# Attention and mixture-of-experts block: one scatter per choice with destination and weight in the row, scattered early, and causal zeros written by GpSimd

### Which function is being tuned?

```python
xn = _layernorm(x)                       # x: 16 x 512 x 256
q, k = rope(xn @ Wq.T, xn @ Wk.T)        # 16 heads of 16
scores = einsum('bqhd,bkhd->bhqk', q, k) / 4
attn = softmax(where(causal, -inf, scores))
a = einsum('bhqk,bkhd->bqhd', attn, v) @ Wo.T
...
scores = softmax(flat @ router_w.T + router_bias)        # 8192 tokens, 32 experts
topk_scores, topk_idx = top_k(scores, 4);  topk_scores /= topk_scores.sum(-1)
h = silu(einsum('nd,ehd->neh', flat, gate_w)) * einsum('nd,ehd->neh', flat, up_w)
sel = take_along_axis(einsum('neh,edh->ned', h, down_w), topk_idx)
f = (sel * topk_scores).sum(1) + (silu(flat @ sgate_w.T) * (flat @ sup_w.T)) @ sdown_w.T
return x + a + f
```

### What does the change do?

The second score pass makes no mask product; instead GpSimd writes zeros over the exponentials above the diagonal (`zero`), and the value products wait for that. A row of `values` has 258 words: the normed row, the destination and the weight. ScalarE copies each token tile four times into a tile of two slots (`copy` takes one tile at a time), VectorE writes destination and weight into it in two halves (`rank_c`, `ent2`), and one scatter per choice replaces two; `table` with its first fill and its loads by block is gone. The scatters stand early in the order of a batch. A region is one block shorter; what runs over it goes to spare blocks at the end, for which VectorE has new operations in the last batch (`moves`) and in the plan of the blocks. `last_steps`, which puts the fill behind the last scatter of the last batch, is as it was.

```diff
-REGION = TOKENS
+ROW = D + 2
+REGION = TOKENS - P
+RB = REGION // P
 NBLOCK = TOKENS * TOPK // P + E
-TABLE = E * REGION + P
-N_CONSTS, N_EARLY, N_IDENT = 24, 22, 4
+BLANK = E * RB + TOPK
+N_CONSTS, N_EARLY, N_IDENT = 21, 19, 4
...
 ORDER = [
-    ("rankC",), ("gate", 0), ("placeV",), ("s1", 0, 0), ("gth", 0), ("up", 0), ("s1", 0, 1), ("copy",), ("s1", 0, 2),
-    ("gate", 1), ("s1", 0, 3), ("s1", 0, 4), ("gth", 1), ("scat", 0), ("up", 1), ("lnA",), ("gate", 2), ("s1", 0, 5),
-    ("negsplit", 0), ("gth", 2), ("scat", 1), ("s1", 1, 0), ("up", 2), ("s1", 1, 1), ("negT", 0), ("gate", 3),
-    ("lnB",), ("lnC",), ("gth", 3), ("up", 3), ("s2", 0, 0), ("s2", 0, 1), ("s2", 0, 2), ("s1", 1, 2), ("xT", 0),
...
+    ("rankC",), ("gate", 0), ("placeV",), ("copy", 0), ("scat", 0), ("s1", 0, 0), ("gth", 0), ("up", 0), ("s1", 0, 1),
+    ("copy", 1), ("scat", 1), ("s1", 0, 2), ("gate", 1), ("s1", 0, 3), ("s1", 0, 4), ("gth", 1), ("up", 1), ("lnA",),
+    ("gate", 2), ("s1", 0, 5), ("negsplit", 0), ("gth", 2), ("s1", 1, 0), ("up", 2), ("s1", 1, 1), ("copy", 2),
+    ("ent2",), ("negT", 0), ("scat", 2), ("copy", 3), ("scat", 3), ("gate", 3), ("lnB",), ("lnC",), ("gth", 3), ("up", 3), ("s2", 0, 0), ("s2", 0, 1), ("zero", 0, 0), ("s2", 0, 2), ("s1", 1, 2), ("xT", 0),
...
-    ("scat", 2), ("s2", 2, 4), ("negT", 3), ("av", 2, 0), ("av", 2, 1), ("av", 2, 2), ("av", 2, 3), ("s2", 3, 0),
-    ("scat", 3), ("s2", 3, 1), ("avT", 2), ("stack", 0), ("s2", 3, 2), ("s2", 3, 3), ("rank",), ("s2", 3, 4),
...
+    ("s2", 2, 4), ("zero", 2, 2), ("negT", 3), ("av", 2, 0), ("av", 2, 1), ("av", 2, 2), ("av", 2, 3), ("s2", 3, 0),
...
-    values = nc.dram_tensor("values", (E * REGION, D), F32, kind="Internal").ap()
+    values = nc.dram_tensor("values", ((BLANK + 1) * P, ROW), F32, kind="Internal").ap()
     sum_dram = nc.dram_tensor("sum_dram", (TOKENS, D), F32, kind="Internal").ap()
-    table = nc.dram_tensor("table", (TABLE, 2), I32, kind="Internal").ap()
...
+        xs = in_gu([P, 2, TOPK, ROW])
...
             def scatter(b, step, env):
                 t = step[1]
-                pool.wait_ge(xs_ready, NT * b + NT)
-                pool.wait_ge(slots, b + 1)
+                pool.wait_ge(xs_ready, NT * b + t + 1)
+                pool.wait_ge(slots, 2 * b + 1 + t // 2)
                 hold(pool, passed_pool)
-                for k in range(TOPK * t, TOPK * (t + 1)):
-                    pool.indirect_dma_start(table[:, :], bass.IndirectOffsetOnAxis(ap=slot[:, k:k + 1], axis=0),
-                                            entry[:, k, :], None).then_inc(scattered, 16)
+                for j in range(TOPK):
+                    k = TOPK * t + j
                     pool.indirect_dma_start(values[:, :], bass.IndirectOffsetOnAxis(ap=slot[:, k:k + 1], axis=0),
-                                            xs[:, k // TOPK, :], None).then_inc(scattered, 16)
+                                            xs[:, t % 2, j, :], None).then_inc(scattered[t % 2], 16)
+            def zero(b, step, env):
+                _, g, i = step
+                u0, nu, step_, cnt = [(0, 2, SEQ, 1), (2, 2, 3 * P, 2), (4, 1, 2 * P, 2)][i]
+                pool.wait_ge(S["probs"], done("probs", b, NU2 * g + u0 + nu - 1))
+                hold(pool, passed_pool)
+                at = probs[g % 2][:, u0:u0 + nu, :].rearrange("p u n -> p (u n)")
+                if cnt == 2 and step_ == 2 * P:
+                    views = [at.rearrange("p (w n) -> p w n", n=2 * P)[:, :, 0:P]]
+                else:
+                    views = [at.rearrange("p (w n) -> p w n", n=SEQ)[:, :, lo:lo + P] for lo in range(0, SEQ, 3 * P)[:cnt]]
+                for view in views:
+                    ins = pool.affine_select(out=view, in_=view, compare_op=ALU.is_ge, fill=0.0, base=0,
+                                             pattern=[[0, 4 if nu > 1 or step_ == 2 * P else 2], [1, P]], channel_multiplier=-1)
+                ins.then_inc(zeroed, 1)
             def fill(b, step, env):
                 pool.wait_ge(fill_ready, 1)
                 for e in range(E):
                     pool.indirect_dma_start(values[:, :], bass.IndirectOffsetOnAxis(ap=fill_row[:, e:e + 1], axis=0),
-                                            zeros[:, :], None, bounds_check=E * REGION - 1, oob_is_err=False
+                                            pad_row[:, :], None, bounds_check=BLANK * P - 1, oob_is_err=False
                                             ).then_inc(filled, 16)
...
+                t = step[1]
                 act.wait_ge(xn_ready, NT * (b + 1))
-                act.wait_ge(scattered, SCATTERS * b)
-                for t in range(NT):
-                    nc.scalar.activation(xs[:, t, :], xn[:, t, :], ACT.Copy).then_inc(xs_ready, 1)
+                act.wait_ge(scattered[t % 2], SCATTERS * b + 16 * TOPK * (t // 2))
+                nc.scalar.activation(xs[:, t % 2, :, 0:D], xn[:, t:t + 1, :].broadcast_to([P, TOPK, D]), ACT.Copy
+                                     ).then_inc(xs_ready, 1)
...
+            def weights_of(half):
+                t = slice(2 * half, 2 * half + 2)
+                return nc.vector.tensor_tensor(
+                    xs[:, :, :, D + 1], pr4[:, t, :],
+                    zs[:, 3, t].rearrange("p (t o) -> p t o", o=1).broadcast_to([P, 2, TOPK]), ALU.mult)
+            def rows_of(half):
+                return nc.vector.tensor_copy(
+                    xs[:, :, :, D].bitcast(I32),
+                    dest_f[:, 2 * TOPK * half:2 * TOPK * (half + 1)].rearrange("p (t j) -> p t j", t=2))
+            def moves():
+                late(nc.vector.tensor_scalar(is_over[:], counts[:], float(REGION), None, ALU.is_gt))
+                late(nc.vector.tensor_copy(over[:, 0, LEAD:], is_over[:]))
+                for k in range(5):
+                    late(nc.vector.tensor_tensor(over[:, (k + 1) % 2, LEAD:], over[:, k % 2, LEAD:],
+                                                 over[:, k % 2, LEAD - (1 << k):LEAD + E - (1 << k)], ALU.add))
+                late(nc.vector.tensor_tensor(moved[:], over[:, 1, LEAD:], is_over[:], ALU.subtract))
+                late(nc.vector.tensor_scalar(moved[:], moved[:], float(P), float(E * REGION - REGION), ALU.mult, ALU.add))
+                late(nc.vector.tensor_tensor(moved[:], moved[:], region[:], ALU.subtract))
+                late(nc.vector.tensor_scalar(is_over[:], is_over[:], 0.5, float(SKIP), ALU.is_lt, ALU.mult))
+                late(nc.vector.tensor_tensor(moved[:], moved[:], is_over[:], ALU.add))
+                def bc(a):
+                    return a.rearrange("p (o e) -> p o e", o=1).broadcast_to([P, NT, E])
+                late(nc.vector.tensor_tensor(lg[:], pos[:], bc(region[:]), ALU.subtract))
+                late(nc.vector.scalar_tensor_tensor(out=lg[:], in0=lg[:], scalar=float(REGION), in1=bc(moved[:]),
+                                                    op0=ALU.is_ge, op1=ALU.mult))
+                late(nc.vector.tensor_tensor(pos[:], pos[:], lg[:], ALU.add))
             def rank_c(b, step, env):
                 dve.wait_ge(S["ranked"], b + 1)
-                dve.wait_ge(scattered, SCATTERS * b)
-                nc.vector.tensor_tensor(
-                    entry[:, :, 1].bitcast(F32).rearrange("p (t j) -> p t j", t=NT), pr4[:],
-                    zs[:, 3, :].rearrange("p (t o) -> p t o", o=1).broadcast_to([P, NT, TOPK]), ALU.mult)
+                if isinstance(b, int) and b == BATCH - 1:
+                    moves()
+                for s in range(2):
+                    dve.wait_ge(scattered[s], SCATTERS * b)
+                weights_of(0)
                 for t in range(NT):
                     ins = nc.vector.tensor_tensor(onehot[:, t, :, :], onehot[:, t, :, :],
                                                   pos[:, t:t + 1, :].broadcast_to([P, TOPK, E]), ALU.mult)
                 back.link(b, ins)
                 back.link(b, nc.vector.tensor_reduce(slotf[:], onehot[:].rearrange("p t j e -> p (t j) e"), AX.X,
                                                      ALU.add))
-                back.link(b, nc.vector.tensor_copy(entry[:, :, 0], dest_f[:]))
+                back.link(b, rows_of(0))
+                nc.vector.tensor_copy(slot[:], slotf[:]).then_inc(slots, 1)
+            def ent2(b, step, env):
+                for s in range(2):
+                    dve.wait_ge(scattered[s], SCATTERS * b + 16 * TOPK)
+                back.link(b, rows_of(1))
                 back.link(b, nc.vector.tensor_scalar(dest_f[:], dest_f[:], float(SEQ * TOPK), None, ALU.add))
-                nc.vector.tensor_copy(slot[:], slotf[:]).then_inc(slots, 1)
+                weights_of(1).then_inc(slots, 1)
             def fill_rows(b, step, env):
-                nc.vector.tensor_scalar(fill_f[:, 0, :], counts[:], row_p[:, 0:1], None, ALU.add).then_inc(fill_chain, 1)
-                dve.wait_ge(fill_chain, 1)
-                nc.vector.tensor_scalar(fill_f[:, 1, :], fill_f[:, 0, :], float(REGION), float(SKIP), ALU.is_ge,
```

(87 more changed lines are left out.)

53 lines of the change are left out of this document (24 added, 29 removed), and 12 rows, old and new, of the table ORDER.

### Where does the old version spend its time?

How to read it: one execution, slowest core, us unless ns; L and a number is a source line. 1 busy time by engine, 2 the same in 40 slices (tenths; PEclk the granted TensorE clock), 3 DMA queues, 4 the chain that set the end, 5 groups by cost and what they waited for, 6 DMA issues and landing times. The chain is left out here.

```text
span 2108.2 us, 41196 instructions
## 1 busy us (share of the span) xinstructions
PE 1826.7 (87%) x10415; PEld 1101.5 (52%) x10416; DVE 1377.7 (65%) x3411; ACT 760.2 (36%) x1667; POOL 998.8 (47%) x993
## 2 busy tenths in 40 slices
PE   5898999999999999998999999996999999999300
PEld 2354554545545455454554545543788888888300
DVE  6667767676676766867767666662566666666487
ACT  2334333242333433334233342331444444444200
POOL 5455445453444644555445453474455555555200
PEclk8999999899998999999999899986999999999755
DMA  7261551515416154151550514456555555556399
GB/s 138 74 124 37 103 81 50 123 37 102 77 55 115 36 111 85 47 125 36 100 104 30 123 40 96 83 178 211 144 169 169 167 177 172 170 169 180 135 350 322
DMA packets 217741, 255.29 MB, mean 121 GB/s; under 512 B 74421, under 2 KB 166334, under 8 KB 217536
## 3 DMA queue, kind: packets, MB, share of 16 engines
q1 hardware_dynamic: 160000, 161.90, 33.9%
q0 software_dynamic: 35840, 71.63, 10.6%
q10 hardware_dynamic: 21824, 20.98, 3.2%
HBM read 112.54 MB, written 94.64 MB: 98 GB/s over the span
## 5 line engine op out<-in xcount | busy, mean ns | idle before, releaser
L715 DVE TENSOR_REDUCE neg<-ps_u 128x2 f32<-128x768 f32 (+3 forms) x384 | 391.8, 1043 | 162.3 <-PE ps_u L935 158.1
L494 POOL DMA_INDIRECT table<-entry,slot x256 | 255.4, 998 | 366.5 <-ACT xs L578 266.6
L1204 POOL DMA_INDIRECT y_dram<-yb,ent x288 | 283.4, 984 | 223.3 <-issue 171.0
L496 POOL DMA_INDIRECT values<-xs,slot x256 | 248.5, 971 | 83.3 <-issue 83.3
L915 PE MATMUL ps_g<-we_gu 128*128 128x512 f32 x512 | 243.6, 609 | 0.0
L600 ACT ACTIVATE we_d<-ps_u 128x1024 f32<-128x1024 f32 x160 | 161.7, 1022 | 158.9 <-PE ps_u L973 158.9
L600 ACT ACTIVATE probs<-ps_u 128x1024 f32<-128x1024 f32 x160 | 158.9, 1021 | 161.3 <-PE ps_u L973 161.0
L931 PE MATMUL ps_u<-k_st,q_st 48*128 48x128 f32 (+3 forms) x1024 | 187.8, 404 | 31.3 <-DVE neg L715 21.0
L962 PE MATMUL ps_u<-q_st,k_st 50*128 50x512 f32 (+3 forms) x1024 | 173.8, 399 | 42.7 <-DVE neg L715 13.4
L481 POOL TENSOR_TENSOR we_d<-we_d 128x512 f32<-128x512 f32 x64 | 81.3, 1270 | 224.1 <-DVE we_d L685 221.3
L931 PEld LDWEIGHTS ps_u<-k_st,q_st 48*128 48x128 f32 x1024 | 89.0, 191 | 171.5 <-issue 73.5
(11 more groups left out here) (157 smaller groups left out, 3032.6 us busy)
## 6 DMA issues: line engine op xcount, KB each, us to landing
xg<-values SPq DMA_DIRECT2D x288, 128.0 KB
ys<-y_dram SPq DMA_DIRECT2D x64, 512.0 KB, 5.5
q_st<-we_gu SPq DMA_DIRECT2D x192, 128.0 KB, 8.0
k_st<-we_gu SPq DMA_DIRECT2D x192, 128.0 KB, 9.8
we_gu<-x SPq DMA_DIRECT2D x16, 512.0 KB, 7.2
xres<-x SPq DMA_DIRECT2D x16, 512.0 KB, 6.7
sum_dram<-osum SPq DMA_DIRECT2D x16, 512.0 KB, 6.0
we_gu<-wgu_e ACTq DMA_DIRECT2D x16, 512.0 KB
```

The costliest lines, as they stand in the source:

```text
L494: pool.indirect_dma_start(table[:, :], bass.IndirectOffsetOnAxis(ap=slot[:, k:k + 1], axis=0), entry[:, k, :], None).then_inc(scattered, 16)
L496: pool.indirect_dma_start(values[:, :], bass.IndirectOffsetOnAxis(ap=slot[:, k:k + 1], axis=0), xs[:, k // TOPK, :], None).then_inc(scatte ...
L715: nc.vector.tensor_reduce(neg[:, g % 2, i, :, k0:k0 + nk], ps[:, :, 0:nk * n].rearrange("p a (k n) -> p a k n", n=n), AX.X, ALU.max, negat ...
L1204: pool.indirect_dma_start(y_dram[:, :], bass.IndirectOffsetOnAxis(ap=ent[k][:, 0:1], axis=0), yb[k][:, :], None, bounds_check=TOKENS * TOP ...
```

### What were the times without the change?

| | before |
|---|---|
| time, median of 3 runs (lowest to highest) | 2096.66 us (2095.11 to 2102.94) |
| profiled execution: its time, its span | 2110.08 us, 2108.2 us |
| busy over the span: TensorE, VectorE, GpSimd, ScalarE | 87%, 65%, 47%, 36% |
| 700 to 1050 us (attention, about four batches): TensorE, VectorE, GpSimd, ScalarE busy | 327.93, 247.24, 169.64, 131.25 us of 350 |
| the same stretch: granted clock of TensorE, share of the DMA engines | 0.97, 0.38 |
| 1460 to 1470 us (between the stages): TensorE, GpSimd busy | 1.91, 0.67 us of 10 |
| 1500 to 1950 us (expert blocks): TensorE, GpSimd busy | 439.93, 260.73 us of 450 |
| mask products of the second pass (L973), whole run | 122.6 us in 640 matmuls |
| scatters into `table` (L494) and `values` (L496), whole run | 255.4 and 248.5 us in 256 each |

### What happened to the run time?

New time over old: 1.0758, so slower.

The kernel became slower: 2254.29 us, median of 9 runs (2251.4 to 2260.94), beside 2095.53 us for the kernel before in the same comparison (10 runs). The ratio is 1.0758, with a 95% interval of 1.0736 to 1.0779. The profiled execution spans 2258.9 us, 150.7 us more than before; that of the kernel before was 14.6 us slower than its median, so what the traces show of the loss may be up to 1 us a batch too small.

What follows compares the result with a forecast made beforehand. The prediction took TensorE to set the pace in the attention stage and to bound the expert blocks; 2097 - 56 (mask products) + 27 (fill stall) + 6 (VectorE) = 2074 us. It predicted 2072 us, range 2030 to 2104.

Steps and rivals of the forecast that it cites:

- those for exponentials: Second-pass units in a row: TensorE will wait for ScalarE's exponentials, 1.02 us a unit, so 3.5 of 5 us are kept.
- the one for the zeros: Value products in mid-run: waiting for GpSimd's zeroing costs nothing, as other work stands ahead of each reader.
- The mask products: Second score pass: removing them frees 5 us a batch, 3.5 us kept, 56 us in 16 batches.
- The work: Mask products of the second score pass: about 7.5 us a batch, of which 5 us come free since matmul records overlap.
- some of what is freed is kept: Attention stage: 3.5 us a batch kept of the 5 us freed, 1 us in the worst case.
- The zeroing: GpSimd's 16 selects a batch, 14 us: free in the middle of the run, not in the last batch.
- GpSimd's time: One select on four times the elements, estimated at 0.9 us from 294 ns for 128x128.
- The last batch: 32 fills, 40 us, ahead of the zeroing stall TensorE some 35 us; 27 us charged, plus 6 us for VectorE.
- VectorE's operations: End of the run: VectorE's added operations cost 6 us.
- One step had no working: Last batch: ranking ends near 1369 us, fill begins near 1404 after four groups of four scatters at about 1.3 us.
- The strongest way to the other side: Attention stage: TensorE waits for exponentials, keeps 1 us a batch; stall costs 35 us: 2122 us; chance of slower 0.13.
- The scatters: GpSimd loses 16 scatters of 1.0 us a batch; no cost was charged for the scatter change in mid-run.

### Why was the prediction wrong?

The main cause of the measured loss is new waits of TensorE and the slower clock behind them. The change took away mask products that had shortened its waits for other engines, and made its value products wait for zeros written by GpSimd. In the attention stage a batch took 96.50 us instead of 88.66; TensorE was idle for 11.6 us of it instead of 5.7, and 29.0 us of it ran at the lower of the two clock levels instead of 11.2. The steps of the forecast that failed are the prices of these waits: those for exponentials went in at their own length, the one for the zeros at nothing, and the clock had no term.

In runs the loss of 159 us divides like this. With the mask products back and no zeroing, the kernel took 2128.47 us, 30 us above the kernel before. With the mask products out as well it took 2173.95 us, 45 us more. The zeroing added 80 us (2254.29 us), 24 of them in the last batch.

**What the lower clock costs.** In a kernel without mask products and without zeroing, one step of the shared layer was moved between two units of the second score pass, with no work added or taken away. TensorE idled about as long as without the move (9.1 against 8.7 us a batch), the time at the lower clock fell from 26.0 to 17.1 us, and the period, the time of one batch, from 92.55 to 89.31 us: 3.24 / 8.9 = 0.36 us for each us at the lower clock. Batches of one trace without the move give about the same: 88.6 us with 17.1 us at the lower clock, 92.2 us with 27.3. By that price the change lost 17.8 x 0.36 = 6.4 us a batch to the clock and 5.9 us to more idle time (11.6 against 5.7), and 7.8 us is what the period grew, so some 4.5 us of work were saved. This account uses one price for all stretches and is an estimate; the period, the idle time and the clock are measured.

**The mask products.** The forecast was that their removal frees 5 us a batch and that 3.5 us of it are kept, 1 us at worst. The work was sized rightly: with no zeroing in either, the kernel without mask products had 18.7 us more at the lower clock (6.7 us by the price above) and 0.9 us more idle time, and its period was only 3.06 us longer, so 6.7 + 0.9 - 3.1 = 4.5 us were freed. The step that failed is that some of what is freed is kept. Without zeroing, taking the mask products out made the kernel slower, from 2128.47 to 2173.95 us. The products had covered part of TensorE's waits for ScalarE's exponentials (1.02 us each): without them the waits for ScalarE from 700 to 1050 us grew from 6.1 to 16.2 us, and in the first chain of units of a batch, behind waits of 0.89 and 0.41 us, the clock fell. The forecast had these waits, but priced them at their own length. Total idle time did grow by no more than 0.9 us a batch; the 18.7 us at the lower clock turned the gain into a loss.

**The zeroing.** The forecast held it to be free in the middle of the run, since each zeroing has other work ahead of its reader. Wrong. GpSimd's time was even overestimated (0.9 us a select; it took 0.63). But its list is in order, and the last zeroing of group 1, the second of the four groups of heads, stands behind the two adds of a rope part, of which the second waits for a copy of ScalarE. The value product waited 3.04 us, and 17 us at the lower clock followed. Put on top of mask products, the zeroing cost 121 us (2128.47 to 2249.72, one run); without them 80 us (2173.95 to 2254.29), the wait of the last batch included in both.

The 17 us are not all that wait's. Without mask products and with no zeroing at all, the clock still fell at the same place for 14 us, behind waits of 0.62 and 0.41 us for VectorE; with mask products and no zeroing a batch had 7.3 us at the lower clock in all. So either half of the change brings the clock down by itself, and the two do not add up: 26.0 us a batch with the mask products out, 20.0 us with the zeroing alone, 29.0 us with both. With only two value products moved to where the zeros were ready, the time fell from 2254.29 to 2168.05 us and the period to 90.68 us. That is 5.8 us less, while taking the zeroing out altogether gave 4.0 us, so part of it comes from the new place of the two products and not from the wait.

The Trainium skill, "PSUM — Partial Sum Buffer", section "Engine vs sequencer instructions", calls GpSimd's queue a strict FIFO; the trace agrees, with a select whose data were ready at 866.5 us starting at 872.03 us.

**The last batch.** The forecast charged 27 us for the fill, which stands ahead of the zeroing, and 6 us for VectorE's operations. The sizes came out. TensorE waited 29.3 us for GpSimd there, the last batch and what follows took 33.7 us longer, and with the fills spread behind the zeroings 24 us of that came back (773.4 to 749.5 us). With no zeroing at all and mask products back, 7.1 us of the 33.7 remain; whether VectorE's operations are what they go to was not tested. One step had no working: the forecast put the fill 35 us behind the ranking, and its 16 scatters of 1.3 us make only 21.

**The strongest way to the other side** named the two right places, waits for exponentials and the stall of the last batch, and came to 2122 us. It missed another 132 us because it, too, gave the waits no effect on the clock and held the zeroing to be free in the middle of the run, and the scatters to cost nothing.

**The scatters** were taken to cost nothing. With mask products and no zeroing, what is left of the change cost 1.3% (1.0097 to 1.0162); the traces show 0.8 us of it in each period and 7.1 us behind the last copy of the values. TensorE idles 2.1 us more a batch there; which of the early scatters, the fourfold copies and VectorE's second half does it was not tested.

The traces show two levels of TensorE's clock, 0.50 and 1.00 of full speed. The Trainium skill, "TensorE: Matmul & The Clock Gate", part 1, says the same: two states of 1.2 and 2.4 GHz, of which the lower is the default state, which activity releases. Here a chain of units with waits of 0.89 and 0.41 us was followed by a fall, while a single wait of 1.49 us for a transfer, in the kernel with the moved step, was not. Why the one and not the other, and why a low stretch then lasts 3 us in one batch and 17 us in another, these runs don't show.

### What carries over to other kernels?

Where one engine is busy nine tenths of the time at its full clock, work taken from it isn't a gain by itself: look whether that work covers a wait. Here waits of 0.89 and 0.41 us in a chain of units were followed by some ten us at half the clock. Before a step goes to an idle in-order engine, go through the list of that engine for what stands ahead of the step, and what that in turn waits for; GpSimd's busy share of 47% before the change said nothing about it. Work that is there anyway can be moved to where the waits are: one step moved gave back 42 us, two value products moved 86 us.

### What was not expected of the hardware?

The kernel with 640 matmuls more in it was 45 us faster (2128.47 against 2173.95 us), at a granted clock of 0.96 instead of 0.86 from 60 to 1320 us. And batches of one trace with the same instructions took 85.4 us with 6.8 us at the lower clock and 92.1 us with 27.3 us, so that much of the difference between two versions can lie in where the clock falls. The length of a wait alone doesn't tell it: the clock stayed at 1.00 behind a wait of 1.49 us, and fell for 14 us behind waits of 0.62 and 0.41 us.
